# A mixture-of-experts layer: new order of work and loads in its first ten microseconds

### What does this kernel compute?

```python
rw = softmax(cond_8)                              # router, 8 experts
w, sel = top_k(rw, 2)
w = w / w.sum(-1)                                 # dense_w: w at the chosen experts, else 0
mlp = lambda x, g, u, d: (gelu(x @ g) * (x @ u)) @ d     # 128 -> 512 -> 128
out = sum_e dense_w[:, e] * mlp(x, skill_gate[e], skill_up[e], skill_down[e])
x = x + out + mlp(x, shared_gate, shared_up, shared_down)
h = einsum('btc,erc->bter', x, As)                # low rank, 8 x 16
x = x + x @ W_base.T + b_base + 2 * einsum('bter,eor,be->bto', h, Bs, cond_8)
```

### What was edited?

It acts on the first unit and on what feeds it.

- The logits (4 KB) are loaded through GpSimd's queue; SP's queue now begins with the first tile of `x`. ScalarE's queue loads the first 256 columns of the shared weights (gate and up of the first step) apart from the rest. The block of ones for the counting product is made by a GpSimd memset, no longer loaded with the constants.
- Both products of the first step, gate and up, are plain f32 products of the loaded data. The third step writes banks OB and D0, so it does not wait for G0 and U0. The counting products stand between gate and up of the second step.
- ScalarE: exp, then the high parts of `x`, of the first and of the second third of the shared weights, then the gelu table. VectorE: the whole choice of experts, then the low parts of `x` and of the weights; some small operands of the choice lie in PSUM bank D1.
- There are 6 warm-up products for 7, on a block of 128 columns for 512.

```diff
-WARM = 7
+WARM = 6
...
-C_TRI, C_ONE, C_STEP, C_TRI8, C_B, C_TILE, C_OWN, C_IOTA, C_ID, C_END = np.cumsum(
-    [0, P, P, 2 * STEPS, E * E, 1, UNITS, UNITS, SLOTS, P]).tolist()
+C_TRI, C_STEP, C_TRI8, C_B, C_TILE, C_OWN, C_IOTA, C_ID, C_END = np.cumsum(
+    [0, P, 2 * STEPS, E * E, 1, UNITS, UNITS, SLOTS, P]).tolist()
...
+        ones = sb("ones", [P, P])
...
+        top, topsum, top_f, most = D[1][:, 0:8], D[1][:, 8:10], D[1][:, 10:10 + K], D[1][:, 12:12 + K]
...
+        def g_bank(q):
+
+            return OB if q == 2 else G[q % 2]
+
+        def u_bank(q):
+
+            return D[0] if q == 2 else U[q % 2]
+
         @block.sync
         def _(sp):
-            sp.dma_start(logits[:], cond).then_inc(cond_in, 16)
...
-            def plain_unit(v, after_step=()):
-
-                x = (x_hl[:, 0, v * N:(v + 1) * N], x_hl[:, 1, v * N:(v + 1) * N])
-                for j in range(NB):
-                    q = NB * v + j
-                    gate, up = (slice((2 * j + k) * P, (2 * j + k + 1) * P) for k in range(2))
-                    if q >= 2:
-                        pe.wait_ge(gelu_done, q - 1)
-                    if q == 0:
-                        pe.wait_ge(shared_in[0], 16)
-                        pe.wait_ge(x0_in, 16)
-                        pe.matmul(G[0][:], sh_raw[:, gate], acc[:, 0:N], start=True, stop=True).then_inc(gate_done, 1)
-                        pe.wait_ge(sh_hi_done, 1)
-                        pe.wait_ge(x_hi_done, 1)
-                        pe.matmul(U[0][:], sh_hi[:, up], x[0], start=True, stop=False)
-                        pe.wait_ge(sh_lo_done[0], 1)
-                        pe.matmul(U[0][:], sh_lo[:, up], x[0], start=False, stop=False)
-                        pe.wait_ge(x0_lo_done, 1)
-                        pe.matmul(U[0][:], sh_hi[:, up], x[1], start=False, stop=True).then_inc(up_done, 1)
-                    elif q == 2:
-                        pe.wait_ge(sh_hi_done, 2)
-                        pe.wait_ge(mul_done, q - 1)
-                        for bank, c in ((G[0], gate), (U[0], up)):
-                            pe.matmul(bank[:], sh_hi[:, c], x[0], start=True, stop=False)
-                            pe.matmul(bank[:], sh_hi[:, c], x[1], start=False, stop=False)
-                        pe.wait_ge(sh_lo_done[1], 1)
-                        pe.matmul(G[0][:], sh_lo[:, gate], x[0], start=False, stop=True).then_inc(gate_done, 1)
-                        pe.matmul(U[0][:], sh_lo[:, up], x[0], start=False, stop=True).then_inc(up_done, 1)
-                    else:
-                        product(G[j % 2][:], (sh_hi[:, gate], sh_lo[:, gate]), x, True, True).then_inc(gate_done, 1)
-                        if q >= 2:
-                            pe.wait_ge(mul_done, q - 1)
-                        product(U[j % 2][:], (sh_hi[:, up], sh_lo[:, up]), x, True, True).then_inc(up_done, 1)
-                    if q >= 2:
-                        plain_down(q - 2)
-                    for k, f in after_step:
-                        if k == j:
-                            f()
+            def first_unit():
+
+                raw, x = acc[:, 0:N], (x_hl[:, 0, 0:N], x_hl[:, 1, 0:N])
+                gate, up = ([slice((2 * j + k) * P, (2 * j + k + 1) * P) for j in range(NB)] for k in range(2))
+                pe.wait_ge(first_in, 16)
+                pe.wait_ge(x0_in, 16)
+                pe.matmul(G[0][:], sh_raw[:, gate[0]], raw, start=True, stop=True).then_inc(gate_done, 1)
+                pe.matmul(U[0][:], sh_raw[:, up[0]], raw, start=True, stop=True).then_inc(up_done, 1)
+
+                pe.wait_ge(sh_hi_done, 1)
+                pe.wait_ge(x_hi_done, 1)
+                pe.matmul(G[1][:], sh_hi[:, gate[1]], x[0], start=True, stop=False)
+                pe.wait_ge(x0_lo_done, 1)
+                pe.matmul(G[1][:], sh_hi[:, gate[1]], x[1], start=False, stop=False)
+                pe.wait_ge(sh_lo_done[0], 1)
+                pe.matmul(G[1][:], sh_lo[:, gate[1]], x[0], start=False, stop=True).then_inc(gate_done, 1)
+                count_products()
+                product(U[1][:], (sh_hi[:, up[1]], sh_lo[:, up[1]]), x, True, True).then_inc(up_done, 1)
+
+                pe.wait_ge(sh_hi_done, 2)
+                for bank, c in ((g_bank(2), gate[2]), (u_bank(2), up[2])):
+                    pe.matmul(bank[:], sh_hi[:, c], x[0], start=True, stop=False)
+                    pe.matmul(bank[:], sh_hi[:, c], x[1], start=False, stop=False)
+                pe.wait_ge(sh_lo_done[1], 1)
+                pe.matmul(g_bank(2)[:], sh_lo[:, gate[2]], x[0], start=False, stop=True).then_inc(gate_done, 1)
+                pe.matmul(u_bank(2)[:], sh_lo[:, up[2]], x[0], start=False, stop=True).then_inc(up_done, 1)
+                plain_down(0)
+
+                pe.wait_ge(gelu_done, 2)
+                product(G[1][:], (sh_hi[:, gate[3]], sh_lo[:, gate[3]]), x, True, True).then_inc(gate_done, 1)
+                pe.wait_ge(mul_done, 2)
+                product(U[1][:], (sh_hi[:, up[3]], sh_lo[:, up[3]]), x, True, True).then_inc(up_done, 1)
+                plain_down(1)
...
             def count_products():
 
                 pe.wait_ge(const_in, 16)
+                pe.wait_ge(ones_ready, 1)
                 pe.wait_ge(chosen_ready, 1)
-                pe.matmul(HB[:, 0:E], const_sb[:, C_TRI:C_ONE], chosen[:], start=True, stop=True)
-                pe.matmul(HB[:, E:2 * E], const_sb[:, C_ONE:C_STEP], chosen[:], start=True, stop=True
+                pe.matmul(HB[:, 0:E], const_sb[:, C_TRI:C_STEP], chosen[:], start=True, stop=True)
+                pe.matmul(HB[:, E:2 * E], ones[:], chosen[:], start=True, stop=True
...
-            plain_unit(0, [(1, count_products)])
+            first_unit()
...
-            act.dma_start(sh_raw[:, 0:CH], shared_w[:, 0:CH]).then_inc(shared_in[0], 16)
+            act.dma_start(sh_raw[:, 0:2 * P], shared_w[:, 0:2 * P]).then_inc(first_in, 16)
+            act.dma_start(sh_raw[:, 2 * P:CH], shared_w[:, 2 * P:CH]).then_inc(shared_in[0], 16)
...
             def split_shared(k):
 
+                if k == 0:
+                    act.wait_ge(first_in, 16)
                 act.wait_ge(shared_in[k], 16)
...
-            split_shared(0)
             act.wait_ge(negmax_ready, 1)
             act.activation(expd[:], logits[:], ACT.Exp, bias=negmax[:, 1:2], scale=1.0,
                            accum_out=expsum[:, 0:1]).then_inc(exp_done, 1)
             split_x(0)
+            split_shared(0)
+            split_shared(1)
             act.activation(unused[:, 1:2], g[3][:, 0:1], ACT.Gelu_apprx_tanh)
...
             early_gelu(0)
-            split_shared(1)
             early_gelu(1)
             split_x(1)
+            early_gelu(2)
             split_x(2)
-            early_gelu(2)
             split_shared(2)
             split_x(3)
...
-            dve.memset(g[3][:], 1.0).then_inc(warm_ready, 1)
+            dve.memset(g[3][:, 0:P], 1.0).then_inc(warm_ready, 1)
...
-            split_shared(0)
             dve.wait_ge(exp_done, 1)
             seen(step(dve.reciprocal(expsum[:, 1:2], expsum[:, 0:1])))
             seen(step(dve.tensor_scalar(probs[:], expd[:], expsum[:, 1:2], None, ALU.mult)))
-            split_x(0, x0_lo_done)
-            seen(step(dve.max(top[:], probs[:])))
-            found = step(dve.max_index(top_i[:], top[:], probs[:]))
-            summed = step(dve.tensor_tensor(topsum[:, 0:1], top[:, 0:1], top[:, 1:2], ALU.add))
+            seen(step(dve.max(top, probs[:])))
+            found = step(dve.max_index(top_i[:], top, probs[:]))
+            summed = step(dve.reduce_sum(topsum[:, 0:1], top[:, 0:2], AX.X))
             seen(found)
-            index = step(dve.tensor_copy(top_f[:], top_i[:, 0:K]))
+            index = step(dve.tensor_copy(top_f, top_i[:, 0:K]))
...
             dve.tensor_tensor(chosen[:], hot[:, 0, :], hot[:, 1, :], ALU.add).then_inc(chosen_ready, 1)
+            split_x(0, x0_lo_done)
+            split_shared(0)
...
+                seen(step(dve.tensor_scalar(most, wn[:, 0, :], 1.0 - scale, None, ALU.mult)))
+                dve.scalar_tensor_tensor(wn[:, 1, :], wn[:, 0, :], scale, most, ALU.mult, ALU.add
...
+                dve.tensor_tensor(g[q % NB][:], g[q % NB][:], u_bank(q)[:], ALU.mult).then_inc(mul_done, 1)
...
+            pool.dma_start(logits[:], cond).then_inc(cond_in, 16)
+            pool.memset(ones[:], 1.0).then_inc(ones_ready, 1)
```

More of the change, by code:

```diff
@@ L80, in constants @@
     i = np.arange(P)
-    c[:, C_TRI:C_ONE] = i[:, None] < i[None, :]
+    c[:, C_TRI:C_STEP] = i[:, None] < i[None, :]
     c[:, C_ID:C_END] = np.eye(P)
-    c[:, C_ONE:C_STEP] = 1.0
     c[:, C_IOTA:C_ID] = np.arange(SLOTS)
@@ L155, in moe_lora_kernel @@
         probs = sb("probs", [P, E])
-        top = sb("top", [P, 8])
         top_i = sb("top_i", [P, 8], u32)
-        top_f = sb("top_f", [P, K])
         hot = sb("hot", [P, K, E])
         chosen = sb("chosen", [P, E])
-        topsum = sb("topsum", [P, 2])
-        wn = sb("wn", [P, 3, K])
```

(19 more changed lines are left out.)

### What did one profiled run look like?

The page is one execution under the profiler, slowest core; times in us unless marked ns, Lnnn a source line. Parts: engine busy times, 40 slices in busy tenths (PEclk is TensorE's granted clock), DMA queues, the critical chain, the costliest instruction groups (busy, mean ns, idle before and its releaser), DMA issues.

```text
span 255.2 us, 5243 instructions
## 1 busy us (share of the span) xinstructions
PE 250.6 (98%) x1215; PEld 207.7 (81%) x1215; DVE 226.1 (89%) x403; ACT 179.6 (70%) x332; POOL 152.8 (60%) x461
## 2 busy tenths in 40 slices
PE   7999999999999999999999999999999999999995
PEld 6767898989898989898888888888888878888874
DVE  4789789998989998989999999999986898989892
ACT  6864877777777777777777787776856556666652
POOL 0796793948585949490864356534200999999000
PEclk9999999999999999999999999999999999999999
DMA  7805233343333333333333113330000001111112
GB/s 201 315 3 206 83 126 125 126 123 126 123 123 123 123 123 123 123 125 124 126 123 123 41 82 123 123 113 11 1 5 0 0 0 42 44 41 42 41 44 82
DMA packets 7186, 23.95 MB, mean 94 GB/s; under 512 B 1152, under 2 KB 1920, under 8 KB 7168
## 3 DMA queue, kind: packets, MB, share of 16 engines
q1 hardware_dynamic: 7024, 23.50, 26.9%
q10 hardware_dynamic: 144, 0.26, 0.3%
HBM read 21.66 MB, written 2.10 MB: 93 GB/s over the span
## 4 chain that ended last, share of the span: by engine, by line
PE 92%; DVE 4%; issue 1%; ACT 1%; DVEq 0%; ACTq 0%
PE D L365 9%; PE U L365 9%; PE G L366 9%; PE G L365 9%; PE U L366 9%; PE U L367 9%; PE G L367 9%; PE D L366 9%; PE D L367 9%; PE D L399 1%; PE OB L510 1%; PE OB L365 1%; PE OB L367 1%; PE OB L366 1%; DVE a_lo L943 1%
## 5 line engine op out<-in xcount | busy, mean ns | idle before, releaser
L1215 POOL CAST xg<-x_hl 128x64 fp32r x249 | 69.6, 330 | 32.9 <-issue 32.8
L642 ACT ACTIVATE g<-G 128x512 f32<-128x512 f32 (+1 forms) x94 | 55.6, 592 | 44.4 <-DVE a_lo L943 22.4
L957 DVE TENSOR_TENSOR g<-g,U 128x512 f32<-128x512 f32 (+1 forms) x94 | 63.5, 676 | 14.2 <-PE U L367 7.5
L943 DVE TENSOR_TENSOR a_lo<-g,a_hi 128x512 fp32r<-128x512 f32 (+1 forms) x97 | 68.6, 708 | 0.0
L629 ACT ACTIVATE a_hi<-g 128x512 fp32r<-128x512 f32 (+1 forms) x97 | 59.7, 616 | 0.7 <-DVE g L1111 0.7
L1265 POOL TENSOR_TENSOR w_raw<-y 128x32 f32 x128 | 39.1, 344 | 17.1 <-DVE y L971 17.1
L937 DVE TENSOR_TENSOR w_lo<-w_raw,w_hi 128x512 fp32r<-128x512 f32 x62 | 43.9, 709 | 0.3 <-ACT w_hi L623 0.3
L623 ACT ACTIVATE w_hi<-w_raw 128x512 fp32r<-128x512 f32 x69 | 43.0, 623 | 0.0
L365 PE MATMUL D<-a_hi,w_hi 128*128 128x512 f32 (+2 forms) x92 | 33.4, 364 | 0.2 <-DVE a_lo L943 0.2
L366 PE MATMUL D<-a_lo,w_hi 128*128 128x512 f32 (+2 forms) x92 | 32.5, 354 | 0.0
L367 PE MATMUL D<-a_hi,w_lo 128*128 128x512 f32 (+2 forms) x92 | 32.4, 353 | 0.0
(11 more groups left out here) (205 smaller groups left out, 504.0 us busy)
## 6 DMA issues: line engine op xcount, KB each, us to landing
w_raw<-skill_w SPq DMA_DIRECT2D x23, 768.0 KB, 4.3
acc<-xT SPq DMA_DIRECT2D x8, 256.0 KB, 6.3
out_dram<-w_raw SPq DMA_DIRECT2D x7, 256.0 KB, 2.0
y<-shared_w SPq DMA_DIRECT2D x2, 256.0 KB, 5.0
y<-shared_w ACTq DMA_DIRECT2D x1, 256.0 KB, 2.7
cond_er<-condT SPq DMA_DIRECT2D x16, 4.0 KB
out_dram<-w_raw SPq DMA_DIRECT2D x2, 128.0 KB, 1.7
const_sb<-const SPq DMA_DIRECT2D x1, 213.0 KB, 6.3
```

The lines of the kernel that those rows point to most:

```text
L642: act.activation(g[(ring + j) % NB][:, 0:w], G[j % 2][:, 0:w], ACT.Gelu_apprx_tanh).then_inc(gelu_done, 1)
L943: dve.tensor_tensor(a_lo[a][:, 0:w], U[q % 2][:] if early else g[a][:, 0:w], a_hi[a][:, 0:w].bitcast(f32), ALU.subtract).then_inc(alo_done, 1)
L957: dve.tensor_tensor(U[j % 2][:] if early else g[a][:, 0:w], g[a][:, 0:w], U[j % 2][:, 0:w], ALU.mult).then_inc(mul_done, 1)
L1215: last = pool.tensor_copy(x[:, :, i * S:(i + 1) * S], x_hl[:, :, ds(row[i], S)])
```

### How fast was the old version?

| | |
|---|---|
| time, median of 3 runs | 257.88 us (256.35 to 257.92) |
| profiled execution: its time / its span | 257.0 us / 255.2 us |
| busy TensorE / VectorE / ScalarE / GpSimd | 98% / 89% / 70% / 60% of the span |
| TensorE's share of the chain of waits | 92% |
| DMA share in 0 to 4, 4 to 8, 8 to 12, 12 to 16 us | 0.51, 1.00, 0.98, 0.08 |

### What was expected?

TensorE, busy for 98% of the span, was taken as the bound. Of 0.8 us gained at the start, slow passes left 0.35, with low parts just in time: 257.5 us, range 256.2 to 258.7.

### Did it help?

Change in run time: +1.1%.

The kernel with the change takes 260.1 us (median of 6 runs, 259.51 to 261.84); the kernel before, timed beside it, 257.12 us. The ratio is 1.0114, with a 95% interval of 1.0083 to 1.0145: slower by 1.1%, with an interval that begins at 0.8%. The profiled execution took 260.53 us (mean granted clock 0.993) with a span of 258.7 us, 3.5 us more than before. The six executions differ in TensorE's mean granted clock: at 0.999 and 1.000 they took 259.5 to 259.7 us (three of them), at 0.987 and 0.993 they took 260.5 to 261.8 us.

The account below looks back on a forecast made before the run.

Parts of the forecast that it names:

- Start of the stream: TensorE's first real product: could start near 4.05 us instead of 4.83, after a shorter warm-up, if x has landed.
- Amount of work: First step on TensorE: two plain products, four passes from 4.05 us, end near 6.8; the old step ended at 7.15.
- Gaps: Low parts behind the choice: x's at 6.6 us, weights' at 7.3, just sufficing; GpSimd's queue 0.5 us slower: 0.3 gap.
- the strongest way to slower: Logits land 2 us later, TensorE waits about 2 us for both low parts, 259.6 us; slower had chance 0.04.
- the 0.35 us: First step on TensorE: what remains of the 0.8 us gained at the start after the slow passes take back more than half.

### Why was the prediction wrong?

The prediction was 257.5 us, no measurable change, and the kernel became slower: 260.1 against 257.1 us.

**Main cause.** The change issues the 4 KB of logits at 1.27 us through GpSimd's queue, when the large loads are under way, and at the same time puts the high parts that TensorE needs behind the exp of those logits and the low parts behind the whole choice of experts. The logits landed at 5.3 us, 2.2 us later than before, and TensorE idled 2.52 us in its first unit (some 1.1 us of it because the second low part also ran into GpSimd's, as told below). With the logits as late, but the high and low parts taken off their chain, the kernel took 257.8 us, the time of the kernel before (ratio 1.0, 0.9969 to 1.0031). The new order alone does not do it: with early logits and eight warm-up products it took 256.92 us and TensorE waited under 0.1 us for a low part.

**Start of the stream.** The prediction let the first real product start at 4.05 us, 0.78 us sooner. TensorE was free at 4.01 and started at 4.39: it waited for the first 256 columns of the weights. A small miss; the gain was 0.44 us and not 0.78.

**Amount of work.** The prediction let the two plain products end at 6.8 us; they ended at 6.56 (5.54 and 1.02) in the profiled execution. That number is not a property of the kernel, though. The kernel in which only GpSimd's subtraction was held back has the same instructions up to there, and there they ended at 8.3 us, because the clock rose late (2.07 us for the first of the two, where 1.02 is one at full clock). The prediction let the clock rise at about the time of before, although the shorter warm-up no longer reached to the first product.

**Gaps: the step that failed.** The prediction took the logits' landing from the old queue (first use at 3.12 us), allowed half a microsecond more for GpSimd's queue, and so let the low parts come just in time. The first use came 2.2 us later, and TensorE's three waits for what hung on it took 2.52 us. The length of the choice was right: 2.8 us forecast, 2.4 measured (5.33 to 7.74). The prediction named this as the strongest way to slower, logits 2 us late, about 2 us of waiting for both low parts and 259.6 us, and gave slower by over 1% a chance of 0.04; by the medians it is what happened. That the waits for the two low parts came to 1.89 us, so near to its 2, is in part luck: 1.07 us is the lengthening of VectorE's subtraction (1.76 for 0.69), which it did not have.

**What was not forecast at all: VectorE and GpSimd in each other's way.** Two low parts of the weights, one on each engine, now fall together. VectorE's took 1.76 us for 0.69 and ended at 10.02, which is when TensorE's wait ended. With GpSimd's held back until VectorE's was done, VectorE's took 0.68, ended at 8.95, and the kernel took 258.69 us, still slower than the kernel before (ratio 1.0046): there the clock rose late. The Trainium skill's page "SBUF — State Buffer", section "SBUF: two separate sides", says that the two engines share a pair of ports, that a VectorE operation with two SBUF inputs and a GpSimd operation that reads SBUF lock each other out for the whole instruction, and that the later one waits. The trace agrees: GpSimd's began at 7.75 while VectorE's low part of x ran to 8.33, and ended at 9.47, 1.72 us for the 1.28 it takes alone; VectorE's, begun at 8.26, ended at 10.02, 0.55 us behind GpSimd's. In the kernel before, GpSimd's subtraction also began at 7.75, but beside VectorE multiplications that read one operand from PSUM bank U, and took 1.28 us, as those took their 0.69.

**The sum, read from the profiled execution.** The first down product started 3.85 us later (14.22 against 10.37). The start gave back 0.44 and the first step 0.15 (2.17 for 2.32 us); the three waits cost 2.52; three products behind a wait held the stream for 0.50 each, where one that follows on costs 0.23, 0.8 in all; the third step's six products took 2.51 us (11.71 to 14.22) for 1.49 (8.88 to 10.37), 1.02, at the lower clock. That makes 3.75. The first down product itself then took 1.33 us for 0.86, so at its end the stream was 4.33 us late (15.55 against 11.22). The span grew by 3.5 us; where the other 0.8 us were made up later was not followed.

**The clock, a second cause behind the first.** With the logits at the head of SP's queue again the kernel still took 259.03 us. There its products waited for no low part, but the two plain ones took 2.05 and 1.91 us, where 1.02 is one at full clock: the warm-up ended at 4.0 and x came at 5.0. With two warm-up products more, which close that pause, the same kernel took 256.92 us, and the two took 1.10 and 1.02 (x came at 4.7 in that execution). In the changed kernel itself the clock decides less: the low part at 10.02 sets the third product, whether the two plain ones were fast or slow. With the logits sent through ScalarE's queue, as late as in the change, the first plain product took 2.06 us and the third split product still started when VectorE's low part was done, at 9.91. What the clock adds in the changed kernel comes behind the idle stretch: executions with a mean clock of 0.999 to 1.000 took 259.5 to 259.7 us, those at 0.987 to 0.993 took 260.5 to 261.8. So 2.4 to 2.5 us of the loss stand without it. The idle stretch does not always bring the lower clock: with the logits through ScalarE's queue TensorE waited 0.61 and 1.17 us, the granted clock stayed at 1.00 and the third step's products went at 0.23 us each; one of that kernel's four runs took 261.7 us at a mean clock of 1.0, which the clock does not explain. Why the clock fell in three executions of six stays open.

**What the rest of the change is worth.** With early logits and a warm-up that reaches x the ratio to the kernel before is 0.9983 (0.9965 to 1.0001); with late logits, but the low parts ahead of the choice, and the same warm-up 0.9975 (0.9958 to 0.9993). That is a gain of 0.4 to 0.6 us, clear of noise only in the second, and near the 0.35 us that the prediction had worked out for the first step; it came only with both flaws mended.

### What carries over to other kernels?

Here the same 4 KB were used at 2.9 us when they were issued first and landed near 5.2 us when they were issued half a microsecond later, through either of two queues. So when work is chained behind a small load, price it from a load that was issued at the same time, and see what else hangs on it. A warm-up cut short can cost more than it saves: here it left a pause ahead of the first real product, the plain products took 2.05 and 1.91 us where 1.10 and 1.02 were possible, and two warm-up products more saved 2.1 us. When the order of two engines' work changes, look for operations on VectorE and GpSimd that now fall together: here one took 1.76 us for 0.69.

### What did the runs show of the hardware?

A 4 KB load took 4.03 us from issue to landing through GpSimd's queue and 3.95 us through ScalarE's, both issued near 1.2 us behind the large loads; issued first, at 0.75 us on SP's queue, its first use started at 2.88 us. The Trainium skill's page "Advanced Engine Details and Errata", section "DMA Advanced Topics", puts the first byte at about 1 us on GpSimd's path and at about 600 ns on the others', a difference of 0.4 us; no run here shows such a difference, since 3.95 and 4.03 us are nearly the same. Whether the wait arises in the shared DMA engines or in the queues was not tried.

The same instructions met the clock's rise at different times, in one execution of each of two kernels. In the changed kernel the second pass of the first product, near 5.1 us, already took 0.59 us, as a pass at full clock does; with GpSimd held back, which changes nothing before 7.7 us, that pass took 1.06 us, and products were slow until past 9 us (0.66 us for the one at 8.55, where 0.40 is one at full clock). The Trainium skill's page "TensorE: Matmul & The Clock Gate", section "What's actually happening", says that the rise varies from run to run of one kernel; the traces agree with these two times. The granted clock in the busy time by stretch does not show this early low level: with GpSimd held back it reads 1.00 from 4 to 9 us, where a plain product takes 2.07 us instead of 1.02. Only the durations tell it there.
